# Scan and depthwise stage: copies of eight whole rows, and the residual added by the matmul engine

**Profile.** The page is one execution under the profiler, slowest core; times in us unless marked ns, Lnnn a source line. Parts: engine busy times, 40 slices in busy tenths (PEclk is TensorE's granted clock), DMA queues, the critical chain, the costliest instruction groups (busy, mean ns, idle before and its releaser), DMA issues. The chain is left out here.

```text
span 9718.4 us, 262885 instructions
## 1 busy us (share of the span) xinstructions
PE 7369.5 (76%) x114118; PEld 3890.5 (40%) x114118; DVE 7586.3 (78%) x6593; ACT 3984.0 (41%) x2886; POOL 1054.0 (11%) x1557
## 2 busy tenths in 40 slices
PE   8868885888888888544577577757779488888887
PEld 4553332333333333111344344434446245555554
DVE  7647776999999999799688688868852577777773
ACT  4410002444444444333345344535432355555553
POOL 0001110000000000010111111111110022222222
PEclk9979997999999999766789799979889799999999
DMA  9769997778788797788799899989979499999998
GB/s 324 244 184 350 349 316 173 224 207 244 221 215 233 213 238 214 177 179 172 169 244 254 185 246 253 248 190 254 248 182 242 87 165 172 167 170 169 170 173 130
DMA packets 1841601, 2087.93 MB, mean 215 GB/s; under 512 B 720966, under 2 KB 1475340, under 8 KB 1816716
## 3 DMA queue, kind: packets, MB, share of 16 engines
q1 hardware_dynamic: 1607564, 1534.59, 66.4%
q0 software_dynamic: 182016, 512.34, 20.7%
q10 hardware_dynamic: 51712, 37.76, 1.3%
HBM read 1390.67 MB, written 693.64 MB: 214 GB/s over the span
## 5 line engine op out<-in xcount | busy, mean ns | idle before, releaser
L1144 PE MATMUL sd_ps_d<-sd_tile,sd_diag 32*32 32x512 f32 x27648 | 1117.0, 662 | 568.6 <-DMA sd_tile<-x 555.6
L700 PE MATMUL ve_ps<-ve_S,held_w_dir 128*128 128x512 f32 x2048 | 1148.7, 644 | 493.5 <-DVE ve_S L686 489.3
L675 DVE TENSOR_TENSOR_SCAN ve_S<-ve_gate,ve_xn 128x1024 f32<-128x1024 f32 x512 | 1145.4, 2279 | 74.2 <-DMA ve_gate<-gates 46.3
L1030 DVE TENSOR_TENSOR_SCAN sd_S<-sd_gate,sd_xn 128x2048 f32<-128x2048 f32 x256 | 1131.5, 4420 | 45.5 <-PE sd_ps L1103 36.4
L681 DVE TENSOR_TENSOR_SCAN ve_M<-ve_gate,ve_S 128x1024 f32<-128x1024 f32 x512 | 1145.4, 2279 | 2.9 <-DVE ve_S L678 2.8
L1034 DVE TENSOR_TENSOR_SCAN sd_M<-sd_gate,sd_S 128x2048 f32<-128x2048 f32 x256 | 1132.7, 4425 | 8.8
L701 PE MATMUL ve_ps<-ve_M,held_w_neg 128*128 128x512 f32 x2048 | 1116.0, 628 | 0.0
L1592 PE MATMUL ga_ps<-ga_rows,ga_w_att 32*32 32x512 f32 x28672 | 1020.5, 616 | 110.1 <-DMA ga_rows<-maps 83.3
L784 ACT ACTIVATE ve_img<-ve_ps 128x1024 f32<-128x1024 f32 x256 | 492.2, 1923 | 1329.0 <-PE ve_ps L701 1329.0
L1144 PEld LDWEIGHTS sd_ps_d<-sd_tile,sd_diag 32*32 32x32 f32 x27648 | 649.5, 108 | 940.7 <-issue 780.8
L700 PEld LDWEIGHTS ve_ps<-ve_S,held_w_dir 128*128 128x128 f32 x2048 | 394.1, 202 | 1113.6 <-issue 609.5
(11 more groups left out here) (188 smaller groups left out, 10075.8 us busy)
## 6 DMA issues: line engine op xcount, KB each, us to landing
ve_gate<-gates SPq DMA_DIRECT2D x518, 512.0 KB, 5.5
sp_xin<-x SPq DMA_DIRECT2D x128, 1024.0 KB
iv_xin<-x SPq DMA_DIRECT2D x128, 1024.0 KB, 15.5
x<-iv_xin POOLq DMA_DIRECT2D x128, 1024.0 KB, 8.9
ve_img<-x SPq DMA_DIRECT2D x64, 2048.0 KB
pb<-ve_img SPq DMA_DIRECT2D x64, 2048.0 KB
sd_x_in<-x SPq DMA_DIRECT2D x512, 256.0 KB, 8.4
sd_pb_in<-pb SPq DMA_DIRECT2D x512, 256.0 KB
```

The costliest lines, as they stand in the source:

```text
L675: dve.tensor_tensor_scan(flat(S[:, d, :], r), flat(gate[d], r), flat(xn, r), 0.0, ALU.mult, ALU.add).then_inc(step, 1)
L700: nc.tensor.matmul(out, w_pos[:, first + d, :], S[:, d, e], start=(d == 0 and extra is None), stop=False)
L1030: dve.tensor_tensor_scan(order(S[:, d, :], d), order(g, d), order(xs, d), 0.0, ALU.mult, ALU.add).then_inc(step, 1)
L1144: last = nc.tensor.matmul(ps_d[C * j:C * j + C, q, :].rearrange("p (r w) -> p r w", w=W), diag[C * q:C * q + C, tap, :], tile[C * q:C * q ...
```

**Timings so far.**

- median of 3 runs: 9743.74 us
- the profiled execution: 9720.09 us, span 9718.4 us
- PE busy, whole span: 7369.5 us (76%)
- DVE busy: 7586.3 us (78%)
- ACT busy: 3984.0 us (41%)
- packets moved by DMA: 1841601, 2087.93 MB, of them 1475340 under 2 KB
- scan call without convolution: about 4010 to 4670 us of the span
- three scan calls with convolution: about 4740 to 5480, 5560 to 6300, 6380 to 7165 us

**Reference program.**

```python
# x after layer 0
x = x + L1(_gn(x), weights, conv_w, conv_b)
x = x + L2(_gn(x), w1, b1, w2, b2)
x = x + L3(_gn(x), ...)

def _dir_scan(xT, w_seq):                    # L1, in four directions
    def step(prev, xs):
        xr, wr = xs
        new = jnp.maximum(wr * prev + xr, 0.0)
        return (new, new)
    _, outs = jax.lax.scan(step, xT[0], (xT[1:], w_seq))
    return jnp.concatenate([xT[:1], outs], axis=0)
# L1: ctx = concat(left, right, up, down); relu(einsum('bkhw,ck->bchw', ctx, conv_w) + conv_b)
# L2: pooled = x.mean(axis=(2, 3)); hdn = relu(pooled @ w1 + b1)
#     kernels = (hdn @ w2 + b2).reshape(b, NK, K, K)
#     out = conv_general_dilated(xg, wgt, padding=1, feature_group_count=b * NK)
```

**Modification.** Each group of 32 partitions (a band) now holds 8 whole rows of an image in one run, where a partition held 2 rows of each of the four bands; the copies of `x`, the gates and the stored sum go by one run of 2048 elements for each channel and `pb` by runs of 512 elements (128 before). The convolution's tile has no padding columns (pitch 256, 264 before), so its ten rows are one run; the border taps leave out the missing column and 16 small matmuls with an `edge` operand put the border's value in. VectorE's addition is gone: after the turn TensorE adds `x_in` through four 128x128 identity matmuls in the same PSUM tile, and ScalarE moves the tile to `summed_x` with the sum taken on the way; it then takes the squares. ScalarE does the move ahead of unloading the convolution.

```diff
+ORDER = ((0, 1), (0, 0), (0, 2), (1, 0), (1, 1), (1, 2), (2, 0), (2, 2), (2, 1))
...
-        gt = sb("gate", [P, 2, 2, Q, 512])
-        x_in, xn = sb("x_in", [P, 4, Q, 512]), sb("xn", [P, 2, CE])
-        pb_in = sb("pb_in", [P, Q * Q, 2 * QR])
+        gt = sb("gate", [P, 2, 2, CE])
+        x_in, xn = sb("x_in", [P, 4, CE]), sb("xn", [P, 2, CE])
+        pb_in = sb("pb_in", [P, Q, RC * QR])
         S, M = sb("S", [P, 2, CE]), sb("M", [P, 2, CE])
-        y, seen = sb("y", [P, Q, 512]), sb("seen", [P, CE])
+        y, seen, summed_x = sb("y", [P, Q, 512]), sb("seen", [P, CE]), sb("x2", [P, 2, CE])
...
-            tile, out = sb("tile", [P, RD + 2, PITCH]), sb("out", [P, 2, Q, 512])
-            diag = sb("diag", [P, TAPS, C])
+            tile, out = sb("tile", [P, RD + 2, W]), sb("out", [P, 2, Q, 512])
+            diag, edge = sb("diag", [P, TAPS, C]), sb("edge", [P, 2, 2])
...
-        rows = lambda v, at, b, k, j: bass.AP(v.tensor, at + b * (C * HW) + (k * RC + 2 * j) * W, [[HW, C], [QR * W, Q], [1, 512]])
+        rows = lambda v, at, b, k, g: bass.AP(v.tensor, at + b * (C * HW) + (g * QR + k * RC) * W, [[HW, C], [1, CE]])
+        pairs = lambda v, b, k, j: bass.AP(v.tensor, b * (C * HW) + (k * RC + 2 * j) * W, [[HW, C], [QR * W, Q], [1, 512]])
...
-                        for j in range(Q):
-                            sp.dma_start(gt[C * j:C * j + C, k % 2, d, :, :],
-                                         bass.AP(gates.tensor, d * HW + (k * RC + 2 * j) * W, [[0, C], [QR * W, Q], [1, 512]])
-                                         ).then_inc(gate_full[k % 2], 16)
+                        for g in range(Q):
+                            sp.dma_start(gt[C * g:C * g + C, k % 2, d, :],
+                                         bass.AP(gates.tensor, d * HW + (g * QR + k * RC) * W, [[0, C], [1, CE]])).then_inc(gate_full[k % 2], 16)
...
                 def load_x(n):
                     if n >= 4:
-                        sp.wait_ge(x2_out[n % 4], 64 * (n // 4))
-                        sp.wait_ge(counted, n - 3)
-                    for j in range(Q):
-                        sp.dma_start(x_in[C * j:C * j + C, n % 4, :, :], rows(x1, 0, image(n), chunk(n), j)).then_inc(x_full[n % 4], 16)
+                        sp.wait_ge(back, n - 3)
+                    for g in range(Q):
+                        sp.dma_start(x_in[C * g:C * g + C, n % 4, :], rows(x1, 0, image(n), chunk(n), g)).then_inc(x_full[n % 4], 16)
 
                 def load_pb(n):
                     if n >= 1:
                         sp.wait_ge(fwd_mixed, n)
-                    for j in range(Q):
-                        sp.dma_start(pb_in[C * j:C * j + C, :, :],
-                                     bass.AP(pb.tensor, image(n) * (C * HW) + (chunk(n) * RC + 2 * j) * QR,
-                                             [[HW, C], [QR * QR, Q * Q], [1, 2 * QR]])).then_inc(pb_full, 16)
+                    for g in range(Q):
+                        sp.dma_start(pb_in[C * g:C * g + C, :, :],
+                                     bass.AP(pb.tensor, image(n) * (C * HW) + g * (Q * QR * QR) + chunk(n) * (RC * QR),
+                                             [[HW, C], [QR * QR, Q], [1, RC * QR]])).then_inc(pb_full, 16)
...
-                        sp.dma_start(tile[C * q:C * q + C, r0:r1, COL:COL + W], src).then_inc(d_full, 16)
+                        sp.dma_start(tile[C * q:C * q + C, r0:r1, :], src).then_inc(d_full, 16)
...
                 def store_x2(n):
-                    pool.wait_ge(added, n + 1)
-                    for j in range(Q):
-                        pool.dma_start(rows(x2, W, image(n), chunk(n), j), x_in[C * j:C * j + C, n % 4, :, :]).then_inc(x2_out[n % 4], 16)
+                    pool.wait_ge(moved, n + 1)
+                    for g in range(Q):
+                        pool.dma_start(rows(x2, W, image(n), chunk(n), g), summed_x[C * g:C * g + C, n % 2, :]).then_inc(x2_out[n % 2], 16)
...
+                def move(n):
+                    i, k = n % GI, chunk(n)
+                    act.wait_ge(back, n + 1)
+                    if n >= 2:
+                        act.wait_ge(x2_out[n % 2], 64 * (n // 2))
+                        act.wait_ge(counted, n - 1)
+                    act.activation(summed_x[:, n % 2, :], flat(ps[:, :, :]), ACT.Identity,
+                                   accum_out=sums[:, i, 0, k:k + 1]).then_inc(moved, 1)
+
                 def count(n):
                     i, k = n % GI, chunk(n)
-                    act.wait_ge(added, n + 1)
+                    act.wait_ge(moved, n + 1)
                     if n >= 1:
                         act.wait_ge(counted, n)
-                    act.activation(seen[:, :], flat(x_in[:, n % 4, :, :]), ACT.Identity, bias=neg[:, i:i + 1],
-                                   accum_out=sums[:, i, 0, k:k + 1]).then_inc(summed, 1)
-                    act.wait_ge(summed, n + 1)
-                    act.activation(seen[:, :], flat(x_in[:, n % 4, :, :]), ACT.Square, bias=neg[:, i:i + 1],
+                    act.activation(seen[:, :], summed_x[:, n % 2, :], ACT.Square, bias=neg[:, i:i + 1],
                                    accum_out=sums[:, i, 1, k:k + 1]).then_inc(counted, 1)
...
+                    if n >= 1:
+                        move(n - 1)
+                        count(n - 1)
                     if dw is not None:
                         unload(n)
-                    if n >= 1:
-                        count(n - 1)
                 rectify(STEPS - 1)
...
-                def add(n):
-                    dve.wait_ge(back, n + 1)
-                    xs = flat(x_in[:, n % 4, :, :])
-                    dve.tensor_tensor(xs, xs, flat(ps[:, :, :]), ALU.add).then_inc(added, 1)
...
-                        dve.tensor_copy(tile[:, :, COL - 1:COL + W + 1:W + 1], m.unsqueeze(2).to_broadcast([P, RD + 2, 2]))
-                        dve.tensor_copy(tile[0:C, 0, COL:COL + W], m[0:C, :].to_broadcast([C, W])).then_inc(prepared, 1)
+                        dve.tensor_copy(edge[:, :, :], dw["edge"][:, e, 0:3:2].unsqueeze(1).to_broadcast([P, 2, 2]))
...
-                        add(n - 1)
...
                 def forward(n, start):
                     wait_alone(pe, pb_full, 64 * n + 64, passed)
                     if not start:
-                        wait_alone(pe, added, n, passed)
+                        wait_alone(pe, moved, n, passed)
                     for g in range(Q):
                         for j in range(Q):
                             nc.tensor.matmul(ps[C * g:C * g + C, j, :].rearrange("p (r q l) -> p r q l", q=Q, l=QR), eye[C * j:C * j + C, :],
-                                             pb_in[C * j:C * j + C, Q * g:Q * g + Q, :].rearrange("p q (r l) -> p r q l", l=QR),
+                                             pb_in[C * j:C * j + C, :, 2 * QR * g:2 * QR * g + 2 * QR].rearrange("p q (r l) -> p r q l", l=QR),
                                              start=True, stop=False, tile_position=(C * j, C * g))
...
+                def x_of(n, j):
+                    if isinstance(n, int):
+                        return x_in[:, n % 4, 512 * j:512 * j + 512]
+                    return x_in[:, bass.ds(n % 4, 1), 512 * j:512 * j + 512].rearrange("p s n -> p (s n)")
 
                 def turn(n):
                     wait_alone(pe, rectified, n + 1, passed)
                     for j in range(Q):
                         for g in range(Q):
                             last = nc.tensor.matmul(ps[C * j:C * j + C, g, :], eye[C * g:C * g + C, :], y[C * g:C * g + C, j, :],
-                                                    start=True, stop=True, tile_position=(C * g, C * j))
+                                                    start=True, stop=False, tile_position=(C * g, C * j))
+                    for j in range(Q):
+                        last = nc.tensor.matmul(ps[:, j, :], ident[:, :], x_of(n, j), start=False, stop=True)
                     last.then_inc(back, 1)
 
                 def taps(n, t0, t1, start):
@@ -1136,19 +1140,28 @@
                         wait_alone(pe, prepared, n + 1, passed)
                         if not start:
                             wait_alone(pe, d_counted, n, passed)
-                    for tap in range(t0, t1):
-                        dy, dx = tap // 3, tap % 3
+                    for at in range(t0, t1):
+                        dy, dx = ORDER[at]
+                        c0, c1 = (1 if dx == 0 else 0), (W - 1 if dx == 2 else W)
                         for j in range(Q):
                             for q in range(Q):
                                 row = 2 * j + dy
-                                last = nc.tensor.matmul(ps_d[C * j:C * j + C, q, :].rearrange("p (r w) -> p r w", w=W), diag[C * q:C * q + C, tap, :],
-                                                        tile[C * q:C * q + C, row:row + 2, COL - 1 + dx:COL - 1 + dx + W],
```

(69 more changed lines are left out.)

**After the run.** The kernel now needs 1.5% more time.

The changed kernel takes 9880.99 us (median of 4 runs, 9874.65 to 9901.38) against 9739.85 us before: a ratio of 1.0154, 95% interval 1.014 to 1.0168. It is 141 us slower.

A forecast was written before the change was run, and what follows sets the result against it. VectorE bounds the first scan call, transfers the three convolution calls, then TensorE at 21.3 us a step. Savings of 45 us and 30 to 50 in each of three, together 135 to 190, gave 9590 us, 8 in 10 between 9460 and 9740.

The forecast's parts named there:

- The step that failed: Convolution calls: transfers (DMA share 1.05) set them, TensorE's tile wait 5.2 us a step; fewer short runs bring the tile in time.
- TensorE's own work, 21.3 us: Convolution calls after the change: TensorE has about 21.3 us a step and becomes the bound, 710 us a call with start-up.
- 30 saved: Each of three convolution calls: 30 us saved, perhaps 50 if the stretch at half clock goes.
- VectorE's 2.29 us a step: Four scan calls: VectorE's addition removed, 2.29 us a step, its step falling to about 18.4 us.
- as forecast (45): First scan call, without convolution: 73 us from the addition, part eaten by the longer chain at clock 0.66, so 45 saved.
- The x matmuls were priced: TensorE, each scan step: four 128x128 matmuls, eight records at 0.48 us each, adding 3.4 to 3.8 us.
- The edge matmuls were priced: TensorE, each convolution step: 32 records at the taps' pace of 7.46 us for 215, adding 1.1 us.
- The strongest way to the other side: Scan calls: at half clock first call's step 22 us, convolution steps 24 us, about 9820 us; chance of slower 0.13.
- the whole saving that was forecast: Whole kernel: 135 to 190 us saved over the first scan call and the three convolution calls.

**Why the prediction was wrong.**

The prediction was 9590 us, faster; the kernel became 141 us slower. Ratios below are to the time of the kernel before, measured on the same chip. The convolution calls are the three of the four scan calls that also do the depthwise convolution, 96 steps in all; the tile is that convolution's input.

**The main cause.** The addition of x as four 128x128 matmuls puts 3.72 us on TensorE in every step with convolution, and TensorE's step is the one that counts there. With the long runs, the edge matmuls and no addition on TensorE the kernel took 9581.9 us, a ratio of 0.9839; with the addition on top of them 1.0154, so the addition costs 3.15% of the kernel before, about 300 us. Moved alone into the kernel before, with its short runs, it gives 1.0258. In the convolution calls the addition on top of the long runs costs 346.6 us (2353.6 to 2700.2), 3.61 us a step: nearly its whole busy time. TensorE waits nowhere in these calls for ScalarE's move, the other part of the addition.

**The step that failed: the wait for the tile was put down to the transfers and then left out of the step.** The prediction read a DMA share of 1.05 and a tile wait of 5.2 us a step as one thing and let longer runs remove both. The share did fall, to 0.87 in the first convolution call. The wait stayed at 4.65 us a step, about 4.0 without the two long ones at the start of calls. There is one tile: its load starts when the last tap has been done, and TensorE has only the `pb` copy and two mixes to do meanwhile. In the timeline of the changed kernel the taps began 8.6 and 11.9 us after the issue of the load, with 3.35 and 6.68 us of TensorE's waiting in them. When the turn and the x matmuls were put ahead of the taps, between load and taps, the waits but for the two at the start of calls were gone, with single copies landing hardly sooner (median 5.9 us against 6.0), and the ratio fell from 1.0154 to 0.9982. So the order decides whether TensorE waits for the load. The transfers still bear on the load's length: the DMA share is 1.00 while TensorE waits from 6036.00 to 6042.40, and with the long runs alone the wait fell from 522.9 us in 95 steps to 326.7 in 93.

**So a maximum was taken where the terms add up.** The prediction set a convolution step at TensorE's own work, 21.3 us, with the tile's wait hidden. But one tile makes load and taps take turns, so a step is TensorE's work plus what of the load stays uncovered: 24.7 us in the step from 6009.08 to 6033.80, more in the next. The convolution calls grew by 65.6 us each where 30 saved were forecast. The work of 21.3 us looks well sized beside the kernel with the turn first, and is so in part by luck: there a step is 23.86 us, 2.15 of them waiting for ScalarE, which leaves 21.7, but in those the x matmuls took 5.40 us behind that wait, at a granted clock of 0.67, and not the 3.70 of full clock. At full clock the same work would be about 20.0 us (an estimate, 21.7 less 1.70).

**VectorE's 2.29 us a step bought nothing there.** With the addition gone, VectorE waits 566.3 us in 85 steps for the forward mix. Its addition came off an engine that then wasn't the last to finish.

**What held.** The first call has no convolution and no tile. VectorE is full in it, and 45.1 us were saved, as forecast (45). The forecast took 73 us for the addition and an unpriced part off it, so that the number fits this well is luck. The granted clock there rose from 0.66 to 0.81 with the fuller TensorE, and VectorE's busy time in the same window fell from 644.12 to 584.63 us. The x matmuls were priced at 3.4 to 3.8 us (eight records of 0.48 us are the 3.8; the lower figure has no row) and took 3.72. The edge matmuls were priced at 1.1 us a step and took 0.87 us busy, but leaving them out shortened the convolution calls by 19.1 us only, 0.2 us a step: most of their busy time lies over that of the taps ahead and the turn behind, and the turn's rose from 125.1 to 177.0 us without them. So a busy time isn't yet a cost, even on the engine that sets the pace. Whether the granted clock has a part in it stays open.

**The strongest way to the other side** came near the time for a wrong reason. It took the half clock, a first call that grows and convolution steps of 24 us, and gave 9820 us. The first call gained, and the loss came in the convolution calls at a granted clock of 0.90, 0.88 and 0.87, against 0.90, 0.90 and 0.89 before.

**The long runs** alone were worth the whole saving that was forecast: 1.6% of the kernel, about 157 us where 154 were forecast for all, and 149.8 us of it in the convolution calls. They shorten the load and leave it in the same place in the step. No run tried the new order with the addition left on VectorE, so what both would give together is open.

**What to carry to other kernels.**

- Before a wait for a transfer is booked as bandwidth, look at what starts the transfer. If the consumer's own last instruction starts it (one buffer), the step is work plus what of the load no other work covers, and longer runs only shorten the second term.
- Work moved to an engine isn't hidden by its waits if that engine and a load take turns (3.61 us a step for 3.72 us of matmuls); put it behind the issue of the load and ahead of the first use. Here that order alone was worth 1.7% of the kernel.
- A full-array identity matmul for an addition is dear beside tiled ones: at full clock four of them took 3.70 us, the sixteen tiled matmuls of the turn 1.15 us.

**What the runs showed of the hardware.**

Unrolling TensorE's loop by two cost 543.4 us in 96 steps, 5.7 us each, with the same matmuls. The instruction queue's packets rose from 90 to 540, in the convolution calls from 26 to 473, and TensorE stood idle with nothing in the profile releasing it, up to 8.2 us at a time. That the longer body no longer stays at hand and is fetched again in each pass fits both rows but isn't shown by them; no run here varied the length further, so where the limit lies stays open.

The granted clock follows the tile's wait. Windows of the changed kernel around one wait (length, busy us and records of PE, PEld, DVE, ACT and POOL, then granted clock, DMA share, GB/s):

```profile
6030.00:6036.00 6.00, 5.80 (x177) 3.31 (x150) 2.20 (x1) 4.28 (x5) 0.28 (x1) 1.00 1.00 318
6036.00:6042.40 6.40, 0.00 (x0) 0.00 (x0) 6.29 (x3) 3.79 (x2) 1.90 (x4) 0.72 1.00 241
6042.40:6046.20 3.80, 3.72 (x81) 1.63 (x84) 3.77 (x3) 0.00 (x0) 0.00 (x0) 0.57 1.03 408
6046.20:6051.00 4.80, 4.80 (x69) 1.92 (x64) 4.69 (x3) 0.00 (x0) 0.00 (x0) 1.00 1.04 233
```

TensorE is busy at 1.00 (2.4 GHz), stands idle for 6.40 us in which the clock falls (0.72), and does the first taps at 0.57, mostly at 1.2 GHz; then 1.00 again. The Trainium skill, page "TensorE: Matmul & The Clock Gate", section "Part 1: The HAM clock gate", says that the throttled state is the default and that activity releases it; these rows agree, with 0.72 in the idle stretch and 1.00 again behind the first taps.

The 64 records of those taps took 3.68 us, and 62 records 2.31 us at 6013.91 in the kernel with the turn first, where the granted clock was 1.00. A wait on TensorE thus costs more than its own length, and the same matmul is dearer right behind it. In the kernel with the turn first it is the x matmuls that pay, behind the wait of 2.15 us for the rectification. The first row is the turn, the second the x matmuls:

```profile
6007.40:6008.50 1.10, 1.00 (x32) 0.27 (x32) 0.99 (x3) 1.10 (x1) 0.00 (x0) 1.00 1.03 413
6008.60:6013.80 5.20, 5.20 (x15) 1.99 (x8) 5.17 (x3) 0.73 (x1) 0.00 (x0) 0.67 1.09 332
```

Over the convolution calls the x matmuls took 5.00 us a step there against 3.72 in the changed kernel, and the taps 10.1 us against 11.4 (938.2 us in 93 steps, 995.2 in 87).
